# Second layer's edges: the running sums of a turn in one loop, the queries two turns ahead in a second one

## The diff under test

In each turn the loop over the 17 columns held a running sum and a carried query, one after the other, and the wait for a sum's result stood behind the query that followed it. Now the loop holds the 17 sums alone, each waited for at once, and the 17 carried queries follow in a loop of their own, each waited for at once. The first carried query of a turn raises `q_used`, and the parts of the gather buffer are freed in the first loop.

```diff
                         ins = v.scalar_tensor_tensor(out=to, in0=before, scalar=keep[:, col:col + 1], in1=add,
                                                      op0=ALU.mult, op1=ALU.add)
                     before = to
-                    carried = ln.n
                     if k < BC - 1:
-                        ln.mark(ins)
+                        ln.link(ins)
                     else:
                         ins.then_inc(done, 1)
-                    summed = ln.n
-                    if more:
-                        ln.settle(carried)
-                        if k == 1:
-                            v.sem_inc(q_used, 1)
-                        ln.mark(carry_query(t + 2, k))
-                    if k < BC - 1:
-                        ln.settle(summed)
-                    else:
                         v.wait_ge(done, t + 1)
                     if k + 1 in cut:
                         v.sem_inc(freed, 1)
+                if more:
+                    for k in range(BC):
+                        ln.link(carry_query(t + 2, k))
+                        if k == 0:
+                            v.sem_inc(q_used, 1)
```

## The computation

```python
e = (ee @ We.T).reshape(-1, HEADS, OUTC)
kj = k[src] + e
alpha = jnp.einsum('ehc,ehc->eh', q[dst], kj) * scale
amax = jax.ops.segment_max(alpha, dst, num_segments=n)
expa = jnp.exp(alpha - amax[dst])
asum = jax.ops.segment_sum(expa, dst, num_segments=n)
alpha = expa / (asum[dst] + 1e-16)
msg = (v[src] + e) * alpha[..., None]
out = jax.ops.segment_sum(msg, dst, num_segments=n)
```

## The kernel as it stood

| | |
|---|---|
| time, median of 3 runs | 5221.42 us (5219.85 to 5225.04) |
| profiled execution, its own time | 5234.65 us |
| span of that execution in the profile | 5232.9 us |
| VectorE busy in the span | 3197.3 us (61%) |
| GpSimd busy | 2999.5 us (57%) |
| TensorE busy | 2172.4 us (42%) |
| ScalarE busy | 1658.1 us (32%) |

### One profiled run, no edit

One profiled execution on the slowest core, in us unless ns is written; L12 is line 12 of the kernel. 1 busy time (PEld: TensorE's weight loads), 2 busy tenths in 40 slices (PEclk: granted clock), 3 DMA queues, 4 the chain that ended last, 5 costly groups with the idle time before them and its releaser, 6 DMA issues. The chain is left out here.

```text
span 5232.9 us, 47529 instructions
## 1 busy us (share of the span) xinstructions
PE 2172.4 (42%) x8512; PEld 1609.6 (31%) x8512; DVE 3197.3 (61%) x9718; ACT 1658.1 (32%) x5447; POOL 2999.5 (57%) x3012
## 2 busy tenths in 40 slices
PE   0400000000604888665655555325555666666200
PEld 0300000000403666344434444214444454545100
DVE  3577777776888677668889888765222322232227
ACT  2133333332101222137777777601222222222000
POOL 3577777775300002267777777443677777777740
PEclk9855555555756999865555555565787888888655
DMA  2378888886103600246666666412121222122115
GB/s 84 114 283 298 301 298 297 299 299 243 51 26 137 256 1 29 71 167 220 216 225 216 215 225 213 141 27 66 40 44 39 41 45 39 39 44 42 34 49 209
DMA packets 235171, 743.45 MB, mean 142 GB/s; under 512 B 72322, under 2 KB 127292, under 8 KB 205308
## 3 DMA queue, kind: packets, MB, share of 16 engines
q1 hardware_dynamic: 98476, 488.41, 24.6%
q0 software_dynamic: 121776, 239.79, 17.2%
q10 hardware_dynamic: 14752, 13.51, 0.8%
HBM read 462.70 MB, written 278.81 MB: 142 GB/s over the span
## 5 line engine op out<-in xcount | busy, mean ns | idle before, releaser
L2066 POOL DMA_INDIRECT x1l_ge<-rtable,x1e_src x1024 | 981.0, 958 | 328.4 <-issue 311.6
L1699 POOL DMA_INDIRECT g1e_kv<-kvtable,g_src x782 | 831.0, 1063 | 243.0 <-issue 234.7
L1010 POOL DMA_INDIRECT g0e_zg<-ztable,g_src x782 | 772.8, 988 | 258.8 <-issue 232.0
L1771 ACT ACTIVATE g1e_kv<-g1e_kv 128x32 f32<-128x32 f32 x3128 | 689.9, 314 | 0.0
L1725 PE MATMUL g1e_pe<-g_wedge,g1e_eat 64*128 64x128 f32 x1564 | 414.8, 439 | 454.4 <-DVE g1e_kv L1808 432.6
L1725 PEld LDWEIGHTS g1e_pe<-g_wedge,g1e_eat 64*128 64x128 f32 x1564 | 350.2, 324 | 538.8 <-issue 530.4
L821 PE MATMUL car_pr<-car_diag,g_ones 128*128 128x128 f32 x24 | 9.5, 501 | 1201.8 <-DVE car_diag L776 1201.8
L2201 PE MATMUL x1l_ph<-x1l_xt,x1r_w 128*128 128x320 f32 x1280 | 378.6, 455 | 235.6 <-ACT x1l_ht L2245 235.0
L1057 DVE SCALAR_TENSOR_TENSOR g0e_ob<-g0e_ob,g0e_wd,g0e_zg 128x256 f32<-128x256 f32 x782 | 381.4, 488 | 71.0 <-ACT g0e_zg L1080 12.4
L821 PEld LDWEIGHTS car_pr<-car_diag,g_ones 128*128 128x128 f32 x24 | 6.0, 311 | 1205.6 <-DVE car_diag L776 1205.6
L2211 PE MATMUL x1l_py<-x1r_w,x1l_ht 128*128 128x256 f32 x1600 | 365.4, 389 | 25.9 <-DVE x1l_yb L2117 25.9
(11 more groups left out here) (434 smaller groups left out, 4930.3 us busy)
## 6 DMA issues: line engine op xcount, KB each, us to landing
gat_sums<-g0e_ob SPq DMA_DIRECT2D x46, 2193.0 KB, 8.3
g0e_ea<-in_edge_attr SPq DMA_DIRECT2D x46, 2176.0 KB, 13.9
msg_sums<-g1e_ob SPq DMA_DIRECT2D x46, 1156.0 KB, 4.5
qfirst<-f_zero SPq DMA_DIRECT2D x46, 1088.0 KB
g1e_qd<-qfirst SPq DMA_DIRECT2D x46, 1088.0 KB, 5.2
expert_outputs<-x1l_yb SPq DMA_DIRECT2D x40, 640.0 KB, 3.0
x1g_y<-expert_outputs SPq DMA_DIRECT2D x10, 2560.0 KB, 9.5
g1e_ea<-in_edge_attr SPq DMA_DIRECT2D x46, 544.0 KB
```

Of the source, the lines that this page charges most:

```text
L1010: pool.indirect_dma_start(zg[h][:, k, :], None, ztable, bass.IndirectOffsetOnAxis(ap=g.src[:, col:col + 1], axis=0)).then_inc(z_got[h], 16)
L1699: pool.indirect_dma_start(kv[t % KV][:, k, 0:2 * MSG], None, kvtable, bass.IndirectOffsetOnAxis(ap=g.src[:, col:col + 1], axis=0)).then_in ...
L1771: ins = act.activation(vv, vv, ACT.Copy, scale=kv[t % KV][:, k, 2 * MSG + a:2 * MSG + a + 1])
L2066: pool.indirect_dma_start(ge[k][:, c, :], None, table, bass.IndirectOffsetOnAxis(ap=src[:, col:col + 1], axis=0)).then_inc(got[k], 16)
```

## Forecast, written ahead of the run

The prediction took GpSimd's gathers as the bound before and VectorE after; 44 turns x 4.15 = 183 us of added work less 106 us of absorbed waits gave +77 us, 5298 us, 8 times in 10 between 5278 and 5316 us.

## Measured

The kernel now needs 1.9% more time.

The changed kernel takes 5323.73 us (median of 4 runs, 5323.41 to 5324.34) against 5223.23 us of the kernel before (median of 4 runs, 5219.85 to 5230.09): +100.5 us, a ratio of 1.0191 (95% interval 1.0173 to 1.0209). It is slower, as forecast, but 26 us above the 5298 us forecast and outside the range of 5278 to 5316 us.

The account below looks back on a forecast made before the run.

Parts of the forecast that it names:

- Before the change GpSimd's gathers set the pace, with VectorE close behind, and after it VectorE does: In the changed stage, VectorE's turn grows from about 20.75 to about 24.9 us and becomes the bound.
- A chained instruction costs 0.386 us: Read from 33 queries chained alone, 12.75 us in all; the same 0.386 us each was taken for the sums.
- The rival that they would cost only 0.33 us in the loops: Turn loops: a turn gains only about 2.3 us, 101 us in all, waits absorb it, 5221 us; within 0.2%: chance 0.04.
- A turn has 4.15 us more work: VectorE's sums and queries in a turn take 13.15 us in place of 9.0; over 44 turns 183 us.
- Of the 118.5 us of waits, 106 us fill up: VectorE's waits for gathers absorb 106 us of the added work; 12 us stay, at the start of the stage.
- its +77 us: Whole kernel: 183 us of added VectorE work less 106 us of waits, in series with the later stages, giving 5298 us.

Follow-up runs that it names:

- nine pairs: Against the changed kernel, the first 9 columns of a turn keep overlapping sum-query pairs, then 8 sums and 8 queries stand alone, each waited for: 5219.32 us, ratio 0.9969.
- thirteen pairs: Against the nine-pair kernel, the first 13 columns keep overlapping pairs and only the last 4 sums and 4 queries stand alone: 5223.13 us, ratio 0.9988.

## Looking back

### Why the direction was right and the size was too small

The forecast was 5298 us, 77 us more than before; the kernel took 5323.7 us, 100.5 us more. The main cause is lost overlap on VectorE. Each sum and each carried query depends on the one before it in its own chain. In pairs, one chain ran while the other finished writing, and a sum and a query took 0.53 us. As two separate chains they cost 0.80 us with their semaphores. That is 4.60 us in a turn and 202 us in 44 turns. VectorE's waits for gathers took up 110 us of it, and 93 us are left; the stage measured 92.0 us. With the order of before kept and each instruction waited for at once, the kernel took 5329.4 us against 5235.0 us; with the order of the change kept and the queries made independent of each other (they are then not carried along, which this kernel leaves out), it took 5234.0 us. It is the chain with its waits, not the order of the instructions. The sums stay chained in that last kernel; their extra 110 us in 44 turns went into VectorE's waits for gathers, which fell from 118.5 us to 9.5 us.

**Before the change GpSimd's gathers set the pace, with VectorE close behind, and after it VectorE does: right.** VectorE waited 118.5 us for gathers before and 8.9 us after, GpSimd 3.3 and then 167.4 us for buffers. With only 8 of the 17 columns taken apart, VectorE's turn grew by 2.1 us to 22.89 us, and the kernel took 5219.3 us against 5235.0 us. That first part of the added work is free. The rest is paid in full: from 22.89 to 25.35 us in a turn is 108 us in 44 turns, and the kernel with all pairs kept but each instruction waited for took 110 us more (5329.4 us).

**A chained instruction costs 0.386 us: right for the instruction.** The reading came from 33 chained queries at the start of the stage. The rival that they would cost only 0.33 us in the loops, so that the waits absorb it all, did not show. In the changed loops it is (6.69 - 0.11) / 17 = 0.387 us for a query and (6.59 - 0.33) / 16 = 0.391 us for a sum. Independent queries are listed with a median of 343 ns and start 0.27 us apart, chained ones 0.39 us apart. The Trainium skill, in "Perfetto Trace Analysis", section "Optimizing Scalar/DVE Operations", says that the write-acknowledgement half of a VectorE instruction overlaps with the next one. The traces agree that neighbours overlap, though by 0.07 us of 0.34 and not by half. The Trainium skill, in "VectorE: DVE Perf Modes", section "The DRAIN you can't avoid", also reports a case in which a semaphore after each of eight copies cost nothing extra. For counting alone the traces agree: the independent queries raise a count each, too. What costs 0.12 us for each instruction here is the wait for that count before the next one starts.

**A turn has 4.15 us more work: the step that failed.** The 17 sums and 17 queries measured 13.62 us in place of 9.02 us, so 4.60 us. The forecast left out the four semaphore raises of VectorE in a turn, three that free parts of the gather buffer and one for the query buffer. Each puts 0.11 us between two chained instructions (0.50 us in place of 0.39 between their starts), 0.44 us in a turn. In the pairs of before they were hidden. The timeline of VectorE before shows it: a raise stands between the sixth query, which starts at 2804.07 us, and the sum at 2804.33 us, and the distance is 0.26 us, as without a raise:

```profile
2803.80 0.35 DVE L1855 SCALAR_TENSOR_TENSOR g1e_ob<-g1e_ob,g1e_keep,g1e_kv 128x132 f32<-128x132 f32 x1
2804.07 0.34 DVE L1797 SCALAR_TENSOR_TENSOR g1e_qd<-g1e_qd,g1e_keep 128x128 f32<-128x128 f32 x1
2804.33 0.35 DVE L1855 SCALAR_TENSOR_TENSOR g1e_ob<-g1e_ob,g1e_keep,g1e_kv 128x132 f32<-128x132 f32 x1
```

With the buffer freed once in place of three times, the 16 chained sums took 6.37 us in place of 6.59. With 15 of 17 waits on ScalarE taken out they still took 6.59 us, so waits that are already met are not the cause. 44 x 0.45 = 20 us of the 26 us missed; with them the forecast would have been 5318 us.

**Of the 118.5 us of waits, 106 us fill up: close.** It was 110 us by the trace, 4 us in the changed kernel's favour. The one wait that stays is the one at the start of the stage, 8.9 us where 12 us were allowed.

**The price added to the median of before: a second slip.** The forecast added its +77 us to 5221.4 us, but the 118.5 us of waiting were read from an execution of the kernel before that took 5234.65 us, 13 us more. It is not one of the timed runs, and on the two chips of the experiments the kernel before took 5235.0 and 5231.6 us. The changed kernel's profiled execution is at its median. So the spans differ by 88.8 us and the medians by 100.5 us. It fits that the faster runs of before had less waiting to give; that was not measured, since they have no trace, and the cause stays open.

The terms together: 20 us for the raises and 13 us for the starting point, less 4 us of waits and 4 us by which the stage starts earlier, give 25 us; 26 us were missed.

### What to carry to other kernels

Where VectorE runs two dependent chains of short instructions, as here, keep them interleaved, with each wait placed behind the other chain's instruction: the pair took 0.53 us in place of 0.80 us and hid both the write of a result and the semaphore raises in between. Before adding work to an engine, read how long it waits and for whom; here the work was free up to that wait and paid in full beyond it. In a chained loop count the semaphore raises as terms of the sum, and add the price to the time of the execution in which the waits were read.

### What the runs showed of the hardware that was not expected

- A semaphore raise by VectorE costs 0.11 us between two instructions that wait for each other, and nothing that can be seen between two that overlap.
- The gathers are slower when GpSimd never pauses. Their mean was 1063 ns in the kernel before (longest 2875 ns) and 965 ns in the changed one (longest 1386 ns). The timeline of GpSimd before shows a long one behind the load of the queries at 2801.85 us:

```profile
2801.85 0.33 SPq L1671 DMA_DIRECT2D g1e_qd<-qfirst  x1
...
2804.48 1.02 POOL L1699 DMA_INDIRECT g1e_kv<-kvtable,g_src  x1 [0.30 <-issue]
...
2805.81 2.60 POOL L1699 DMA_INDIRECT g1e_kv<-kvtable,g_src  x1 [0.30 <-issue]
```

  In the changed kernel, where GpSimd has just paused for a buffer, the gathers behind the same load (2822.13 us) take 0.94 to 1.07 us:

```profile
2817.35 0.99 POOL L1699 DMA_INDIRECT g1e_kv<-kvtable,g_src  x1 [4.08 <-DVEq L1864]
...
2822.38 0.98 POOL L1699 DMA_INDIRECT g1e_kv<-kvtable,g_src  x1 [0.30 <-issue]
```

  The later moment of the load is not what helps. With the load as late as in the changed kernel but GpSimd waiting for buffers only 11.3 us in all (the queries made independent), 43 of the 782 gathers were longer than 1.5 us and the mean was 1059 ns. With the load early as before but 177.0 us of such waits (pairs kept, each instruction waited for), none was, and the mean was 961 ns. In the kernel before it was 55, and 54 of them ended 3 to 10 us after a load of the queries was issued. That gathers and load compete for the DMA engines is a guess that no run isolated.
- An undisturbed gather starts 1.25 us after the one before it (2811.36 and 2812.61 us in the kernel before), which makes 21.3 us for 17; the kernel before took 23.25 us, and most of the 2 us between lies in these long gathers, about one in a turn. With nine pairs VectorE's turn of 22.89 us set the pace, only 12 gathers were longer than 1.5 us, and the kernel was 0.3% faster than the one before (0.9956 to 0.9981). With thirteen pairs, a turn of 21.9 us on VectorE, there were 53 long ones and the gain was 0.1% (0.9978 to 0.9997). So more work on one engine made the whole slightly faster. That goes with fewer long gathers; no run shows that these are the cause.
